# Where a sum is zeroed, when the first expert's weights are asked for, and five reordered tails in a four-layer kernel

## The diff under test

Five things, in the order of time. (1) The zeros of `acc_dram` are copied from a constant in memory, and the eight copies are issued in gated attention, behind the last load of the early weights; the zero stores of the experts' block, and their tile, are gone. (2) On GpSimd, mixing's second root (`root_z`) stands ahead of gated attention's last root, and `row_root` of hh behind the squares of mixing's batch B - 2 and not ahead of them. (3) At the end of hh, VectorE subtracts the last `yT_low` between the two sets of statistics that the experts need, and the second set comes last; GpSimd's roots follow that order. (4) The first expert's weights are asked for behind the eight row stores. (5) Two of the three steps of the second token list come behind the naming of the first list.

```diff
@@ gau_layer, sync @@
         s.hedgehog_loads.issue(sp, w)
+        acc_parts = s.acc_dram.rearrange("(b p r) c -> b p (r c)", b=B, p=P)
+        for b in range(B):
+            sp.dma_start(acc_parts[b], w["zeros"]).then_inc(s.zero_out, 16)
@@ gau_layer, gpsimd @@
         scale_ln2(B - 1)
+        s.mix.root_z(pool, 2)
         root(3 * B)
         s.mix.gpsimd(pool)
@@ mix_layer, gpsimd @@
-        root_z(pool, 2)
...
         s.hh.fill_pool(pool)
+        body(B - 2, last=True)
         s.hh.row_root(pool, s.ahead_var, 2)
-        body(B - 2, last=True)
         pool.wait_ge(zT_done, KC * B)
@@ hedgehog, gpsimd @@
+        def next_root(n):
+            pool.wait_ge(next_var, n + 1)
+            s.moe_norms[n].root_shift(pool, next_rstd, n + 1, next_shift)
+
         rest_add(B - 2)
-        for n, norm in enumerate(s.moe_norms):
-            pool.wait_ge(next_var, n + 1)
-            norm.root_shift(pool, next_rstd, n + 1, next_shift)
+        next_root(0)
         root_shift(B - 1)
+        next_root(1)
         rest_add(B - 1)
@@ hedgehog, vector @@
         divide(NG - 1)
-        for n, norm in enumerate(s.moe_norms):
-            norm.stats(nc, steps, [tile_of(x, n, t) for t in range(TT)], next_var, minus=True)
+        one, two = s.moe_norms
+        for t in range(TT):
+            one.tile_stats(nc, steps, tile_of(x, 0, t), t)
         low_yT(NG - 1)
+        one.whole_stats(nc, steps, next_var, minus=True)
         rest_tile(NG - 2, TT - 2)
         rest_tile(NG - 1, TT - 1)
+        two.stats(nc, steps, [tile_of(x, 1, t) for t in range(TT)], next_var, minus=True)
@@ moe, sync @@
-            load(0)
-            sp.wait_ge(fill, 1)
             with sp.Fori(0, B // 2) as i:
...
                     sp.dma_start(z_rows[:, bass.ds(TT * b, TT), 0:D],
                                  o[:, par * TT:(par + 1) * TT, :])\
                         .then_inc(z_out[par], 16)
-                    sp.dma_start(acc_rows[:, bass.ds(TT * b, TT), :], zeros[:, :, :].to_broadcast([P, TT, D]))\
-                        .then_inc(zero_out, 16)
+            load(0)
             sp.wait_ge(score_ready, 1)
@@ moe, gpsimd @@
-            pool.memset(zeros[:, :, :], 0.0).then_inc(fill, 1)
...
-            pool.wait_ge(zero_out, 16 * B)
+            pool.wait_ge(s.zero_out, 16 * B)
@@ moe, vector @@
             for n in range(3):
                 hot(0, 0, n)
-            for n in range(3):
-                hot(1, 1, n)
+            hot(1, 1, 0)
             name(0)
+            hot(1, 1, 1)
+            hot(1, 1, 2)
             name(1)
@@ build @@
+                    ("zeros", np.zeros((P, TT * D))),
...
+        s.zero_out = ctx.enter_context(nc.semaphore("zero_out"))
```

More of the change, by code:

```diff
@@ L725, in gpsimd @@
         s.hh.gpsimd(pool, lambda: root_y(pool, B - 1), lambda: pool.wait_ge(sum_ready, B))
-    p.open_pool, p.square, p.gpsimd = lambda pool: root_z(pool, 1), square, gpsimd
+    p.open_pool, p.root_z, p.square, p.gpsimd = lambda pool: root_z(pool, 1), root_z, square, gpsimd
     def move_past(act, b):
@@ L1609, in moe @@
         next_cand = sb("next_cand", [P, ROUNDS * 3], I32)
-        zeros = sb("zeros", [P, 1, D])
         cols = sb("cols", [P, 2 * P])
@@ L1632, in moe @@
         zbuf_t = lambda par, k: got[:, par, :, :].rearrange("p b c -> p (b c)")[:, k * T:(k + 1) * T]
-        w_in, c_in, fill = sem("w_in"), sem("c_in"), sem("fill")
+        w_in, c_in = sem("w_in"), sem("c_in")
         g_in = sem("g_in")
@@ L1639, in moe @@
         wg_clear = sem("wg_clear")
-        z_out, zero_out, score_out, rows_out = [sem("z_out0"), sem("z_out1")], sem("zero_out"), sem("score_out"), sem("rows_out")
+        z_out, score_out = [sem("z_out0"), sem("z_out1")], sem("score_out")
         shifted, exp_ready, score_ready = sem("shifted"), sem("exp_ready"), sem("score_ready")
@@ L1655, in moe @@
         z_rows = s.z_dram.rearrange("(g p) c -> p g c", p=P)
-        acc_rows = s.acc_dram.rearrange("(g p) c -> p g c", p=P)
         WC = 6
```

## The program it belongs to

```python
x = x + _layernorm(gated_attention(_layernorm(x)))
x = x + _layernorm(mixing(_layernorm(x)))
x = x + _layernorm(hedgehog(_layernorm(x)))
# the fourth: xt is the layer norm of x, (4096, 256)
scores = softmax(xt @ wg)
top_scores, sel = top_k(scores.T, 1024)
token_idx = sel.reshape(-1)
routed = (xt[token_idx] * top_scores.reshape(-1, 1)).reshape(8, 1024, 256)
h = silu(einsum('ecd,edh->ech', routed, w1)) * einsum('ecd,edh->ech', routed, w3)
routed_out = einsum('ech,ehd->ecd', h, w2).reshape(-1, 256)
out = zeros_like(xt).at[token_idx].add(routed_out)
x = x + _layernorm(out)
```

## The kernel as it stood

| what | value |
|---|---|
| median of 3 runs | 1178.96 us (1176.25 to 1180.27) |
| profiled execution, its own time | 1175.64 us |
| span of its profile | 1173.8 us |
| TensorE busy | 953.1 us (81%) |
| VectorE busy | 830.2 us (71%) |
| ScalarE busy | 534.5 us (46%) |
| GpSimd busy | 480.7 us (41%) |
| the 8 row stores to `z_dram`, 512 KB each | 3.3 us from issue to landing (median) |
| the 8 zero stores to `acc_dram`, 512 KB each | 4.2 us from issue to landing (median) |
| the 24 loads of expert weights, 512 KB each | 4.9 us from issue to landing (median) |

### Profiler output for the unedited kernel

One profiled execution on the slowest core, in us unless ns is written; L12 is line 12 of the kernel. 1 busy time (PEld: TensorE's weight loads), 2 busy tenths in 40 slices (PEclk: granted clock), 3 DMA queues, 4 the chain that ended last, 5 costly groups with the idle time before them and its releaser, 6 DMA issues. The chain is left out here.

```text
span 1173.8 us, 23343 instructions
## 1 busy us (share of the span) xinstructions
PE 953.1 (81%) x8707; PEld 767.7 (65%) x8739; DVE 830.2 (71%) x2082; ACT 534.5 (46%) x974; POOL 480.7 (41%) x405
## 2 busy tenths in 40 slices
PE   5999999999898889999999962501899999999900
PEld 4676667666676678777787751300688888889800
DVE  5688888888989689888888753377555665545326
ACT  4334334334576455666556544700344444444314
POOL 1112222211444255655665632102366667655234
PEclk9999999999999999999999985755899999999965
DMA  7100000000000000000000004601245445453155
GB/s 273 47 1 0 0 0 0 0 1 1 1 0 0 1 2 3 2 2 0 0 0 0 1 2 143 213 0 37 92 109 109 104 86 101 113 113 50 23 122 191
DMA packets 51870, 56.99 MB, mean 49 GB/s; under 512 B 11491, under 2 KB 43748, under 8 KB 51812
## 3 DMA queue, kind: packets, MB, share of 16 engines
q1 hardware_dynamic: 37938, 37.98, 9.8%
q0 software_dynamic: 12288, 17.05, 8.6%
q10 hardware_dynamic: 1586, 1.19, 0.3%
HBM read 35.09 MB, written 21.10 MB: 48 GB/s over the span
## 5 line engine op out<-in xcount | busy, mean ns | idle before, releaser
L148 POOL TENSOR_TENSOR ln_rstd<-ln_var,ln_mhalf 128x4 f32<-128x4 f32 x64 | 69.0, 1078 | 297.5 <-DVE ln_var L142 276.2
L1733 POOL DMA_INDIRECT acc_dram<-moe_o,moe_mine x64 | 107.4, 1678 | 111.6 <-ACT moe_o L1807 94.5
L1995 DVE TENSOR_TENSOR moe_h<-bank,moe_gate 128x512 f32<-128x512 f32 x64 | 44.2, 691 | 99.9 <-PE bank L87 99.9
L1724 POOL DMA_INDIRECT moe_got<-z_dram,moe_mine x64 | 71.5, 1118 | 89.6 <-DVE moe_mine L1960 70.4
L1106 POOL TENSOR_TENSOR hh_feat<-hh_ex,hh_rtot 128x1024 f32<-128x1024 f32 x32 | 61.9, 1935 | 107.6 <-DVE hh_rtot L1323 107.6
L85 PE MATMUL bank<-moe_rh,moe_wl 128*128 128x512 f32 x256 | 102.0, 398 | 1.5 <-issue 1.5
L86 PE MATMUL bank<-moe_rl,moe_wh 128*128 128x512 f32 x256 | 100.5, 393 | 0.0
L87 PE MATMUL bank<-moe_rh,moe_wh 128*128 128x512 f32 x256 | 100.4, 392 | 0.0
L1817 ACT ACTIVATE moe_gate<-bank 128x512 f32<-128x512 f32 x64 | 38.3, 598 | 84.9 <-PE bank L87 84.9
L85 PE MATMUL bank<-moe_wh,moe_hl 128*128 128x256 f32 x256 | 72.9, 285 | 0.0
L87 PE MATMUL bank<-moe_wh,moe_hh 128*128 128x256 f32 x256 | 72.4, 283 | 0.0
(11 more groups left out here) (290 smaller groups left out, 2970.7 us busy)
## 6 DMA issues: line engine op xcount, KB each, us to landing
moe_raw<-in_w SPq DMA_DIRECT2D x24, 512.0 KB, 4.9
x<-in_x SPq DMA_DIRECT2D x8, 512.0 KB, 12.5
z_dram<-moe_o SPq DMA_DIRECT2D x8, 512.0 KB, 3.3
acc_dram<-moe_zeros SPq DMA_DIRECT2D x8, 512.0 KB, 4.2
cl_y<-acc_dram SPq DMA_DIRECT2D x8, 512.0 KB, 4.6
out<-cl_y SPq DMA_DIRECT2D x8, 512.0 KB, 2.9
moe_got<-z_dram,moe_mine POOLq DMA_INDIRECT x64, 2.9
acc_dram<-moe_o,moe_mine POOLq DMA_INDIRECT x64, 3.8
```

The lines of the kernel that those rows point to most:

```text
L148: pool.tensor_tensor(self.rstd[:, :], self.var[:, :], self.mhalf[:, :], ALU.pow).then_inc(rstd_ready, 1)
L1724: pool.indirect_dma_start(got[:, e % 2, j, :], None, s.z_dram, rows_of(e, j))\
L1733: pool.indirect_dma_start(s.acc_dram, rows_of(e, j), o[:, j, :], None, compute_op=ALU.add)\
L1995: nc.vector.tensor_tensor(h[:, q % 2, :], bank[4 + q % 2][:, :], gate[:, q % 2, :], ALU.mult)\
```

## Forecast, written ahead of the run

The time was taken as a relay from mixing to hh, token choice and experts, with waits at handovers and TensorE bounding mixing and experts otherwise; 4 + 3.2 + 5.9 + 2.2 = 15.3 us off 1179, about 1164 us, range 1159.5 to 1170.

## Timing with the edit

The edit saved 1.2% of the run time.

The changed kernel takes 1163.09 us (median of 4 runs, 1160.92 to 1164.6) against 1178.3 us (4 runs, 1176.25 to 1180.27): ratio 0.9876, 95% interval 0.9855 to 0.9897. The profiled executions have spans of 1159.1 and 1173.8 us, 14.7 us apart.

A forecast was written before the change was run, and what follows sets the result against it.

The forecast's parts named there:

- End of mixing: GpSimd does mixing's squares before hh's row root, so TensorE's 3.93 us wait for them goes; 4 us taken.
- The reason given: End of mixing: the squares' wait goes, the product (6.32 us) may gain without idling ahead; VectorE's row work holds the next batch.
- End of hh: VectorE's last low part, reached at 703.02, comes ahead of the second statistics and first closing sums, at about 699.8: 3.2 us less.
- Row stores: Experts' block: first store goes at about 720.4, not 722.23, lands 3.3 us later; ScalarE's third normalization starts near 724: 5.9 us less.
- the weights come some 50 us before they are needed: Experts' block: loaded behind the row stores, the first expert's weights still arrive some 50 us before they are needed.
- Token lists: First list's naming, at 813.07 behind three steps, comes at 810.8 behind one; 2.2 us earlier, and the gather with it.
- Mixing's second root moved ahead on GpSimd: Start of mixing: the earlier root gives nothing.
- since VectorE is full there: Start of mixing: the reason given for the second root's move gaining nothing.
- The zeros' copying overlaps compute: Gated attention: copying the zeros overlaps compute that uses no such queue; no term in the sum.
- The way to slower that was named: Eight copies, 4.2 us or more each, hold up gated attention's fetches for 34 us, giving 1198 us; chance of slower 0.02.

## Afterwards

### Why the prediction was right, and in which steps it was not

The forecast was 1164 us, from a sum of 4 + 3.2 + 5.9 + 2.2 = 15.3 us; the kernel gained 15.2 us by the medians and 14.7 by the two profiled executions. Three of the four terms hold to within 0.4 us. The row stores were put 1.2 us too high, a loss of 1.1 to 1.3 us at mixing's second root was put at nothing, and a gain of 1.5 us at the gathers was left out. That these misses nearly cancel, so that the total fits this closely, is luck.

The main cause of the outcome: four handovers between stages end earlier, and nothing behind them takes the time back. The two largest were tested alone with four times each. With the first expert's weights put back ahead of the row stores the kernel took 1167.72 us against 1163.09, and with hh's row root put back ahead of mixing's squares 1167.23; in their traces the handover itself is 4.8 and 3.5 us longer. The token lists were put back in one run, and in its trace the first expert's first matmul came 4.25 us later behind the top scores, of which 2.26 are the list's own steps; the end of hh was read from the traces and not put back.

- **End of mixing, where hh's row root now follows mixing's squares: 4 us forecast.** 4.4 us measured from the end of mixing's product of batch 1 to hh's first projection; with the row root alone put back that stretch was 3.5 us longer, and the product took 5.38 us. The other 0.9 us is what the product of the kernel before, at 6.32 us, was slower than that. The reason given holds: TensorE's wait for the squares is gone (3.93 us before), and the product behind it runs at full clock (3.62 us and not 6.32, with a granted clock of 1.00 over 376 to 386 us and not 0.66); VectorE's row work holds a part back, as forecast, in a wait of 1.66 us.
- **End of hh, where the last low part moved between the two sets of statistics: 3.2 us forecast.** 3.3 us measured. TensorE waited 4.40 us for that part before and waits 1.04 us now. No run put it back by itself. Five of the six experiments' traces have this order with a shorter piece, 12.4 us and not 13.07: TensorE's last products took 0.28 us each there (granted clock 1.00 with mixing's second root put back) and 0.41 us in the changed kernel's own trace, at 0.50. At the faster clock the gain is 4.0 us.
- **Row stores, now ahead of the first expert's weights, 5.9 us forecast: mis-sized, 4.7 us measured.** The mechanism holds, and it was the weights alone: with the weights behind the row stores but the zero stores back in their old place, ScalarE's third normalization started 9.5 us after the block was entered, with the weights ahead 15.6 us. The forecast let the first store go as soon as SyncE's last constant was issued, 6.0 us after the entry, and land 3.3 us later; it went at 6.9 us, 0.8 us behind that constant's issue, and the normalization followed 3.9 us behind. In the four other runs with this order the normalization began 9.9 to 10.3 us after the entry, but the top scores came no sooner: 35.9 to 36.2 us behind the entry in all five traces, and 40.5 in the kernel before, so that 4.3 to 4.6 us is what the next step got. The Trainium skill (DMA: Bandwidth & Descriptors, section Queues, rings and completion order) says that each DMA engine takes up a queue's descriptors in ring order, and that the completion signal follows all earlier writes of that engine. The traces agree: behind 1.5 MB of weights the same store was awaited for 7.3 us, without them for 3.2 to 3.9. The forecast that the weights come some 50 us before they are needed holds for VectorE only: ScalarE waited 1.45 us for them, until 746.73, but for copies that VectorE first uses at 803.90, so that this wait cost nothing that shows.
- **Token lists, with the first one named ahead of two steps of the second: 2.2 us forecast.** 2.27 us measured to the naming. What followed was left out of the sum: the second expert's weight loads start 6.82 us behind the first gather and not 4.26, and the first four gathers land in at most 3.0 us each and not 4.3. That gave another 1.5 us up to the first matmul. With the list's steps put back the loads started at 4.26 us again, and the slowest gather took 4.8 us.
- **Mixing's second root moved ahead on GpSimd, "gives nothing": wrong, it cost 1.1 to 1.3 us.** The step that failed was "since VectorE is full there". VectorE was full before (14.59 us busy of the 15 from 309 to 324), and nothing came earlier on it; but TensorE's work did come earlier, and its idle time moved from a place ahead of transposes to a place directly ahead of the product that the others wait for. Behind 3.89 us of idling that product took 5.38 us and not 3.62, in a stretch with a mean granted clock of 0.72, and VectorE waited 0.96 us for it. With the root alone put back, the product took 3.62 us, VectorE didn't wait, and hh began 1.1 us earlier; with the gap filled by matmuls that nobody uses it also took 3.62 us, at a clock of 1.00 throughout. The Trainium skill (TensorE: Matmul & The Clock Gate, section What's actually happening) describes the slow clock as the default and activity as what releases it, and the trace agrees, with a delay: 2.4 GHz was granted through the 3.89 us of idling and until between 319 and 320 us, with the product begun at 318.23, 1.2 GHz from then to about 323 us, and 2.4 GHz again when TensorE had been busy all that time.
- **The zeros' copying overlaps compute: right.** A copy took 7.9 us to land (median), about twice the old store, and gated attention ended as before (its last scaling on GpSimd began at 301.15 us, and at 301.09 in the kernel before). The way to slower that was named, 34 us of fetching held up by the copies, didn't occur. Moving the zeros also gained nothing that a run showed: with them back in the experts' block one run took 1162.55 us.

### What to carry to other kernels

In a chain of stages, look for the engine that is first in line at a handover and doing something that is needed later; moving that work back was followed by gains of 2.3 to 4.4 us at three handovers here. What stands ahead in a queue counts like an instruction: 1.5 MB of weights, which ScalarE first touched 36 us after they were asked for (720.36 and 756.16 in the kernel before), held up the row stores, and with them 4.7 us. Before an operation is moved forward because its engine has a gap, check where the idle time of the others goes: idle time directly ahead of the work that everybody waits for can cost more than the same idle time elsewhere, since TensorE ran slow for a time behind it in both orders here: where it hit the awaited product, that took 5.38 us and not 3.62, where it hit transposes and a product that nobody waited for yet, hh began 1.1 us sooner. And ask of every earlier start which transfers it will now run beside, or escape.

### What the runs showed that was not expected

Runs of one kernel differ by up to 4.0 us (the kernel before 1176.25 to 1180.27, the changed kernel 1160.92 to 1164.6), and between the traces of different kernels a part of such a difference is TensorE's clock in one place. Whether it also sets the runs of one kernel apart is not shown, as each kernel left one trace. VectorE's fourth hh projection comes 21.67 us behind the first in the kernel before, in the changed kernel and in the run with the second root put back, and 23.1 to 23.2 us behind it in the other five runs, with the same instructions and hardly any difference in the times ahead of it; the rest of hh then keeps that distance. TensorE's transposes there (start us, length us), and the stretch from 413 to 421 us (length, busy us of each engine with counts, granted clock, DMA share, GB/s), in the changed kernel and in the run with the second list's steps put back:

```profile
418.23 1.09 PE L1447 MATMUL bank<-ident,hh_feat 128*128 128x128 f32 x8
...
413.00:421.00 8.00, 5.56 (x115) 4.84 (x117) 6.25 (x12) 4.06 (x7) 4.99 (x4) 1.00 0.01 2
```

```profile
418.49 1.97 PE L1447 MATMUL bank<-ident,hh_feat 128*128 128x128 f32 x8
...
413.00:421.00 8.00, 5.55 (x108) 4.78 (x109) 6.25 (x11) 4.14 (x8) 4.98 (x4) 0.84 0.01 2
```

The same eight transposes take 1.09 us or 1.97 us, in stretches with a mean clock of 1.00 and 0.84, after the same 5.6 us of idling at 402 to 408 us in both. Why the clock was granted sooner in one than in the other no run shows. For a reader of traces it means that a difference of 1.5 us between two whole spans can come from here, and that pieces cut at the same instructions tell more.
